# Local attention stages reordered: TensorE's work cut into pieces, PSUM banks reassigned, weight packs issued two periods earlier

**Profiler page.** One profiled execution on the slowest core, in us unless ns is written; L12 is line 12 of the kernel. 1 busy time (PEld: TensorE's weight loads), 2 busy tenths in 40 slices (PEclk: granted clock), 3 DMA queues, 4 the chain that ended last, 5 costly groups with the idle time before them and its releaser, 6 DMA issues. The chain is left out here.

```text
span 1180.8 us, 27532 instructions; the slowest of 8 cores (1160.0 to 1180.8 us)
## 1 busy us (share of the span) xinstructions
PE 934.5 (79%) x11457; PEld 747.6 (63%) x11457; DVE 802.3 (68%) x1639; ACT 608.9 (52%) x1376; POOL 594.2 (50%) x644
## 2 busy tenths in 40 slices
PE   6897668999888888887996699679878866867643
PEld 4675456878777777776776556556756645546532
DVE  3665566887688678776782454568834687588766
ACT  2542356777677667766675166358853511221131
POOL 2342276676677676766672045367721424476000
PEclk8898777888899889989997799869988987979875
DMA  7000011021211212122101300001024000000000
GB/s 248 2 1 1 1 49 56 20 69 38 87 38 54 72 37 85 41 72 58 30 24 60 121 25 1 1 14 25 19 79 176 1 0 1 1 1 1 1 0 9
DMA packets 12765, 47.79 MB, mean 40 GB/s; under 512 B 1696, under 2 KB 2720, under 8 KB 11744
## 3 DMA queue, kind: packets, MB, share of 16 engines
q1 hardware_dynamic: 12640, 46.02, 12.4%
HBM read 32.12 MB, written 0.26 MB: 27 GB/s over the span
## 5 line engine op out<-in xcount | busy, mean ns | idle before, releaser
L800 POOL TENSOR_TENSOR l0ffn_rotated<-l0ffn_rotated,l0ffn_r 128x1024 f32<-128x1024 f32 x48 | 113.7, 2369 | 54.1 <-DVE l0ffn_r L979 54.1
L1099 PE MATMUL ps<-l0ffn_wqkv_upper,l0ffn_hT 128*128 128x512 f32 x288 | 105.2, 449 | 20.8 <-DVE l0ffn_r L979 10.8
L806 POOL TENSOR_TENSOR l0ffn_rotated<-l0ffn_rotated,l0ffn_rn 128x1024 f32<-128x1024 f32 x48 | 106.1, 2210 | 3.3
L888 ACT ACTIVATE l0ffn_pr<-ps,l0ffn_negmax 128x64 f32<-128x64 f32 x384 | 81.0, 361 | 40.7 <-DVE l0ffn_negmax L1000 40.7
L1099 PEld LDWEIGHTS ps<-l0ffn_wqkv_upper,l0ffn_hT 128*128 128x128 f32 x288 | 54.6, 210 | 31.8 <-DVE l0ffn_r L979 11.7
L1124 PE MATMUL ps<-l0ffn_kT,l0ffn_qT 64*32 64x64 f32 x3072 | 43.2, 238 | 35.1 <-issue 35.1
L1159 PE MATMUL ps<-weights,l0ffn_aoT 128*128 128x128 f32 x384 | 62.4, 328 | 6.3 <-ACT l0ffn_aoT L899 4.8
L1124 PEld LDWEIGHTS ps<-l0ffn_kT,l0ffn_qT 64*32 64x32 f32 x3072 | 35.5, 111 | 49.5 <-issue 49.4
L311 PE MATMUL ps<-ones,ident 128*128 128x128 f32 x288 | 46.7, 339 | 24.6 <-DVE bn_st L258 24.6
L1159 PEld LDWEIGHTS ps<-weights,l0ffn_aoT 128*128 128x128 f32 x384 | 57.0, 235 | 9.5 <-issue 6.2
L971 DVE TENSOR_TENSOR l0ffn_rotated<-ps,l0ffn_tables_scaled 128x1024 f32<-128x1024 f32 x48 | 58.4, 1218 | 6.3 <-ACT l0ffn_squares L872 5.3
(11 more groups left out here) (478 smaller groups left out, 2820.2 us busy)
## 6 DMA issues: line engine op xcount, KB each, us to landing
l0ffn_values_shifted<-l0ffn_values SPq DMA_DIRECT2D x24, 384.0 KB, 3.5
weights<-in_l0ffn_mlp SPq DMA_DIRECT2D x6, 537.0 KB, 7.1
weights<-in_l0ffn_q SPq DMA_DIRECT2D x6, 512.0 KB, 5.2
weights<-in_l0ffn_k SPq DMA_DIRECT2D x6, 512.0 KB, 5.3
weights<-in_l0ffn_v SPq DMA_DIRECT2D x6, 512.0 KB, 5.2
weights<-in_l0ffn_out SPq DMA_DIRECT2D x6, 512.0 KB, 6.5
l0ffn_values_shifted<-l0ffn_values SPq DMA_DIRECT2D x18, 128.0 KB, 3.6
weights<-in_l2ffn SPq DMA_DIRECT2D x1, 2288.0 KB, 9.4
```

The source lines that it names most:

```text
L800: nc.gpsimd.tensor_tensor(rq[:, i % 2, x], rq[:, i % 2, x], r2[:, x], ALU.add).then_inc(*G(i, "rot", x))
L806: nc.gpsimd.tensor_tensor(v, v, rn[:, i % 2, x].unsqueeze(2).to_broadcast([P, H, E]), ALU.mult).then_inc(*G(i, "unit", x))
L888: last = nc.scalar.activation(pr[:, g * SPAN:(g + 1) * SPAN], s[:, g * SPAN:(g + 1) * SPAN], ACT.Exp, bias=nm[:, i % 2, g:g + 1])
L1099: last = nc.tensor.matmul(C.bank((Q, K, VALUES)[x] + hf), hT[:, part, at:at + P], w[:, col:col + 512], start=(k == 0), stop=(k == 2))
```

**Starting point.**

| what | us |
|---|---|
| median of 3 runs | 1178.58 |
| lowest and highest | 1174.35, 1193.57 |
| the profiled execution's own time | 1182.58 |
| its span on core 2, first to last instruction | 1180.8 |
| spans of the 8 cores | 1160.0 to 1180.8 |
| PE busy in the span (matmul, 11457 instructions) | 934.5 |
| PE weight loads (11457) | 747.6 |
| DVE, ACT, POOL busy | 802.3, 608.9, 594.2 |

**Computes.**

```
def _layer(x, wqkv, qs, ksc, wo, lg, lb, w1, b1, w2, b2):
    h = shift_token(x)                       # half the features come from the token before
    q, k, v = split(h @ wqkv)                # heads of 64
    q, k = l2norm(q) * qs, l2norm(k) * ksc   # then rotary_xpos
    o = local_attention(q, k, v)             # each window sees itself and the one before
    x = x + o @ wo
    h = layernorm(shift_token(x)) * lg + lb
    a, g = split(h @ w1 + b1)
    return x + (a * gelu(g)) @ w2 + b2
```

**Patch.** It keeps every computation and every instruction, and changes when and where they are done, for both local stages.

- TensorE: `project` is called by halves, `scores` by quarters behind a `scores_mask` of its own, `weigh_values` by quarters; the order of the period is new. Mix, shift and all that follows up to the sum with the attention's output move from item p-2 to item p-3.
- The banks are given out anew; with them come new waits (`turn_input` for the exponentials of item i-2, `turn_unit` of the queries for the last sines, `project` of the values for y of item p-3) and some leave.
- ScalarE, VectorE and GpSimd have new orders. GpSimd rotates both queries and keys of item p in period p.
- SP issues the q, k and v packs two places earlier and the out and mlp packs two places earlier, and waits for `weigh_values` of item i-2 before it overwrites the shifted values.

```
--- before.py
+++ after.py
@@ -142,15 +142,16 @@
 LOADS = {
...
               ("l0ffn_mlp_1", None)),
-    "l0ffn": dict(first=(), last=(("l1attn", "l0ffn_projected"), ("l1ffn", "l0ffn"),
+    "l0ffn": dict(first=[], last=(("l1attn", "l0ffn_projected"), ("l1ffn", "l0ffn"),
                                   *((f"l1ffn_{k}_{l}", "l0ffn") for l in range(DEPTH1) for k in LAYER_PACKS))),
...
 for _l in range(1, DEPTH0):
-    for _t, _k in enumerate("qkv"):
-        LOADS["l0ffn"][NT * (_l - 1) + _t] = ((f"l0ffn_{_k}_{_l}", f"l0ffn_split_{_k}_{_l - 1}"),)
+    for _t, _k in zip((-2, -1, 0), "qkv"):
+        LOADS["l0ffn"].setdefault(NT * (_l - 1) + _t if NT * (_l - 1) + _t >= 0 else "first", []).append(
+            (f"l0ffn_{_k}_{_l}", f"l0ffn_split_{_k}_{_l - 1}"))
 for _l in range(2, DEPTH0):
-    LOADS["l0ffn"][NT * (_l - 1) + 3] = tuple((f"l0ffn_{_k}_{_l}", f"l0ffn_{_l - 2}") for _k in ("out", "mlp"))
+    LOADS["l0ffn"][NT * (_l - 1) + 1] = tuple((f"l0ffn_{_k}_{_l}", f"l0ffn_{_l - 2}") for _k in ("out", "mlp"))
 class Common:
@@ -728,8 +729,8 @@
         layers.append(f)
-    Q, K, VALUES, QT, KT, SCORES, PT, O = 6, 0, 0, 6, 2, 2, 4, 4
-    YT, MIX, SHIFTED, HNT, GATE_UP, DOWN = 5, 5, 7, 4, 2, 6
+    Q, K, VALUES, QT, KT, SCORES, PT, O = 6, 2, 6, 2, 4, 4, 6, 0
+    YT, MIX, SHIFTED, HNT, GATE_UP, DOWN = 5, 1, 0, 0, 0, 7
...
     mask = S.sb("mask", [P, 2, P], BF16)
@@ -780,6 +781,8 @@
         for i in range(ITEMS):
...
             sp.wait_ge(*V.at(i, "values"))
+            if i >= 2:
+                sp.wait_ge(*PE.at(i - 2, "O"))
             sp.dma_start(vs[WIN:P, i % 2, :], vn[0:P - WIN, i % 3, :]).then_inc(moved[i % 2], 16)
...
                 sp.dma_start(vs[0:WIN, i % 2, :], vn[P - WIN:P, (i - 1) % 3, :]).then_inc(moved[i % 2], 16)
@@ -839,20 +842,18 @@
         nc.gpsimd.memset(hid[:, :, HC - 1, :], 1.0).then_inc(filled, 1)
...
         for p in range(ITEMS + 3):
-            if exists(p - 1):
-                rotated(p - 1, 1)
+            if exists(p + 1):
+                tables(p + 1)
             if exists(p - 2):
                 probs(p - 2)
-            if exists(p - 1):
-                unit(p - 1, 1)
-            if exists(p + 1):
-                tables(p + 1)
+            if exists(p - 3):
+                over_deviation(p - 3)
             if exists(p):
...
                 unit(p, 0)
-            if exists(p - 2):
-                over_deviation(p - 2)
+                rotated(p, 1)
+                unit(p, 1)
...
         def upper_part(l, x):
@@ -923,29 +924,28 @@
         eng.wait_ge(*before)
...
         for p in range(ITEMS + 3):
+            if exists(p - 3):
+                keep_out(p - 3)
             if exists(p):
...
                 upper_part(0, 2)
+            if exists(p - 1):
+                keep_queries(p - 1)
+            if p % NT > 0 and p // NT + 1 < DEPTH:
+                upper_part(p // NT + 1, p % NT - 1)
+            if exists(p):
+                square(p, 0)
+            if exists(p - 1):
+                keep_keys(p - 1)
+            if exists(p):
+                square(p, 1)
             if exists(p - 3):
                 keep_normed(p - 3)
-            if exists(p - 1):
-                keep_queries(p - 1)
-            if exists(p - 3):
                 gelu(p - 3)
-            if exists(p):
-                square(p, 0)
             if exists(p - 2):
                 keep_probs(p - 2)
-            if exists(p):
-                square(p, 1)
-            if exists(p - 1):
-                keep_keys(p - 1)
-            if p % NT > 0 and p // NT + 1 < DEPTH:
-                upper_part(p // NT + 1, p % NT - 1)
-            if exists(p - 2):
-                keep_out(p - 2)
             if exists(p - 1):
@@ -1049,6 +1049,8 @@
         nc.vector.memset(hT[64:P, :, 0:1].bitcast(F32), 0.0).then_inc(*V("pad"))
...
         for p in range(ITEMS + 3):
+            if exists(p - 1):
+                keep_values(p - 1)
             if exists(p - 2):
...
             if exists(p):
@@ -1057,48 +1059,51 @@
                 lower_part(0, 1)
...
                 eng.wait_ge(filled, FILLED)
+            if exists(p - 3):
+                add_attention(p - 3)
             if p >= 1 and (p - 1) % NT > 0 and (p - 1) // NT + 1 < DEPTH:
                 lower_part((p - 1) // NT + 1, (p - 1) % NT - 1)
-            if exists(p - 1):
-                keep_values(p - 1)
             if exists(p - 3):
-                hidden(p - 3)
+                moments(p - 3)
             if exists(p):
                 cosines(p, 0)
+            if exists(p - 3):
+                normalise(p - 3)
+            if exists(p):
                 sines(p, 0)
...
                 seed(p)
-                cosines(p, 1)
+            if exists(p - 3):
+                hidden(p - 3)
             if exists(p - 1):
                 maximum(p - 1)
-            if exists(p - 2):
-                add_attention(p - 2)
-            if exists(p):
-                sines(p, 1)
-            if exists(p - 2):
-                moments(p - 2)
             if exists(p - 3):
                 add_mlp(p - 3)
-            if exists(p - 2):
-                normalise(p - 2)
+            if exists(p):
+                cosines(p, 1)
+                sines(p, 1)
...
                 eng.wait_ge(*V.at(i - NT, "y"))
+            if i >= 2:
+                eng.wait_ge(*A.at(i - 2, "exp"))
             nc.tensor.transpose(ps[:, YT, 0:P], C.y[:, i % NT, :], C.ident[:, :]).then_inc(*PE(i, "yT"))
-        def project(i, x):
+        def project(i, x, hf):
             l, at = i // NT, i % NT * P
-            if begins(i):
+            if hf == HALVES:
+                return
+            if begins(i) and hf == 0:
                 eng.wait_ge(*V.at(l, "split", x))
...
+            col = x * INNER + hf * 512
+            for k, (part, w) in enumerate(((1, upper[:, l % 2]), (0, upper[:, l % 2]), (0, lower[:, l % 2]))):
+                last = nc.tensor.matmul(C.bank((Q, K, VALUES)[x] + hf), hT[:, part, at:at + P], w[:, col:col + 512],
+                                        start=(k == 0), stop=(k == 2))
+            if hf == HALVES - 1:
+                last.then_inc(*PE(i, "qkv", x))
...
             eng.wait_ge(*G.at(i, "unit", x))
@@ -1107,26 +1112,29 @@
                                            rq[:, i % 2, x, c * P:(c + 1) * P], C.ident[:, :])
...
-        def scores(i):
+        def scores_mask(i):
             t = i % NT
...
                                  mask[:, int(t > 0), :].unsqueeze(1).to_broadcast([P, 4, P]), start=True, stop=True)
...
+
+        def scores(i, s):
+            t = i % NT
...
+            if s == 3:
+                last.then_inc(*PE(i, "S"))
...
             eng.wait_ge(*G.at(i, "probs"))
@@ -1135,10 +1143,11 @@
                                            pr[:, h * P:(h + 1) * P], C.ident[:, :])
...
-        def weigh_values(i):
-            eng.wait_ge(*A.at(i, "pT"))
-            eng.wait_ge(moved[i % 2], moved_by[i])
-            for c in range(CH):
+        def weigh_values(i, part):
+            if part == 0:
+                eng.wait_ge(*A.at(i, "pT"))
+                eng.wait_ge(moved[i % 2], moved_by[i])
+            for c in range(part * CH // 4, (part + 1) * CH // 4):
...
                             last = nc.tensor.matmul(ps[r * E:(r + 1) * E, O + w, c * n + WIN * j:c * n + WIN * (j + 1)],
...
-            last.then_inc(*PE(i, "O"))
+            if part == 3:
+                last.then_inc(*PE(i, "O"))
...
             wo = layers[i // NT]["wo"]
@@ -1195,50 +1205,71 @@
         for p in range(ITEMS + 3):
...
                 turn_input(p)
+            if exists(p - 1):
+                eng.wait_ge(*V.at(p - 1, "sin", 1))
+                turn_unit(p - 1, 0)
+            if exists(p - 3):
+                mix_heads(p - 3)
+            if exists(p):
+                eng.wait_ge(*V.at(p, "hT"))
+                if p >= 1:
+                    eng.wait_ge(*V.at(p - 1, "values"))
+                project(p, 0, 0)
+            if exists(p - 3):
+                shift_tokens(p - 3)
+            if exists(p):
+                project(p, 0, 1)
+            if exists(p - 1):
+                if p == ITEMS:
+                    eng.wait_ge(*A.at(p - 2, "exp"))
+                turn_unit(p - 1, 1)
+                eng.wait_ge(*A.at(p - 1, "qT"))
+            if exists(p):
+                project(p, 1, 0)
+                project(p, 1, 1)
+            if exists(p - 1):
+                if p == 1:
+                    eng.wait_ge(filled, FILLED)
+                scores_mask(p - 1)
+                scores(p - 1, 0)
             if exists(p - 3):
...
             if exists(p - 1):
-                if p >= ITEMS:
+                scores(p - 1, 1)
+            if exists(p - 3):
+                gate_and_up(p - 3)
+            if exists(p - 2):
+                if exists(p):
+                    eng.wait_ge(*V.at(p, "sin", 0))
+                elif p == ITEMS:
+                    eng.wait_ge(*V.at(p - 1, "values"))
```

(49 more changed lines are left out.)

32 lines of the change are left out of this document (12 added, 20 removed).

**Effect.** Faster: a run takes 3.3% less time than it did.

The changed kernel took 1140.32 us (median of 4 runs, 1139.44 to 1173.64) where the kernel before took 1180.74 beside it: ratio 0.967, 95% interval 0.962 to 0.973. Forecast: 1148, own range 1134 to 1163. The profiled execution's slowest core was core 7, with a span of 1138.5 us.

The account below looks back on a forecast made before the run. TensorE's instruction-fetch halts (35.1 us) and 20.6 us periods in l0ffn were taken as the bound. Steady part -35, filling -2, emptying -1, second stage +7: -31 from 1182.6 gives 1151.6; the median lay 4.0 lower, so 1148, range 1134 to 1163.

Parts of the forecast that it names:

- The halts: TensorE's instruction-fetch waits at the first local stage's scores: 2 us left of 35, ends 0 and 18.
- the emptying: End of the first local stage: turn_probs of item 23 held back 3 us, 4.4 of halts leave; -1, ends -4 and +4.
- The period: First local stage, start to start: 17.8 us, 18.25 with lower_part, mean 18.1, closed by turn_input waiting for the exponentials.
- TensorE's work in a period: First local stage: TensorE's matmuls and transposes summed to 16.0 us a period at full clock, with no instruction added.
- lower_part: VectorE operation in 15 of 24 first-stage items, mean 2.7 us; such periods take 18.25 us instead of 17.8.
- the term +16: First local stage, core 2: about seven periods at granted clock 0.81 cost 2.3 us more each, 16 in all.
- rival A: Denser matmuls hold the clock at 0.81 through the first local stage, periods 20.4 us, total about 1179 us; chance 0.21.
- Packs: Earlier weight-pack loads, for which ScalarE waited 27.3 us before line 860: worth 0, ends 0 and -10.
- The second stage: l1ffn, 8 items: 0.8 us more in each of 5 periods and 3 for its emptying; +7, ends -4 and +14.
- B: Half of the first local stage's 35 us of halts stays: +16 us, total time 1164 us; chance 0.14.
- C: New waits drop TensorE to 1.2 GHz in most first-stage periods: 20.9 us a period, total 1192 us; chance 0.13.
- D: The first local stage's loop through the exponentials closes sooner: 17.1 us a period, total 1127 us; chance 0.06.

Follow-up runs that it names:

- experiment 3: The kernel before with ten more small f32 matmuls ahead of the first attention stage; 1189.3 us in a single execution.
- experiment 2: The changed kernel with mask and all scores moved behind turn_probs, directly before the value products, both in one piece; 1236.9 us, ratio 1.048.
- experiment 1: The changed kernel with its four score pieces joined where the first stood, and its four value pieces likewise; 1191.9 us, ratio 1.010.
- experiment 7: The kernel before with packs loaded earlier, and value copies and packs issued only after the same item's scores; 1143.3 us, ratio 0.967.
- experiment 8: The changed kernel with one unused 128x1024 ScalarE copy ahead of the exponentials in l0ffn; 1147.9 us in a single execution.
- experiment 9: The changed kernel with the last item's probabilities, values and mix pulled ahead in the last but one period of l0ffn; 1149.3 us, ratio 0.968.
- experiment 4: The kernel before with the new, earlier list of pack loads alone; 1159.5 us, ratio 0.985.
- experiment 5: The changed kernel with the old list of pack loads; 1189.2 us, ratio 1.000.
- experiment 6: The kernel before with SP holding value copies, and packs behind them, until the same item's scores are done; 1305.1 us, ratio 1.105.

**Why the forecast came near, and which steps failed.**

**The halts: right.** 35.1 us became none in the 21 periods of every core, and 0.5 to 2.2 in the emptying. Experiment 3 shows the cause (the place in the program), experiment 2 that nearness of the two runs of small matmuls brings them back. The blocks of 128 matmuls with their loads come out of the counts in experiment 3. The Trainium skill ("Runtime: NRT & Kernel Launch", Instruction fetch mechanics) has blocks of 256 instructions, which agrees; its "mostly hidden" doesn't hold for these halts, and the prediction was right to weigh the 35.1 us higher. But the pieces are not what removes them: in experiment 1 they are whole and the halts stay away. Scores and values had to be set apart; the cutting pays for handovers. My walk had this in it as a schedule and never priced it: a run without the pieces I held equal to one with them.

**The period: 17.93 for 18.1, with the wrong thing closing it.** Step by step in the period above (zero is 347.45): keys turned at 5.2 (I had 5.1), mask 7.4 (7.6), first quarter 8.0 (8.1), gate and up 9.2 (8.9, and 9.3 with its wait), turn_probs 10.7 (10.65), first value quarter 12.9 (12.9), exponentials done 17.55 (17.8). So far the walk was right. The term that failed is "TensorE's work in a period", 16.0: it is 17.35 here. Of the 1.35 that are missing, 1.0 lies behind the first value quarter, where values, down and value projection take 5.04 us and my sum had 4.0. There a value quarter takes 0.60 us (360.34 to 360.94) where a quarter of 1.9 is 0.48, down 0.86 for 0.64, and half a projection 0.89 for 0.73: the price of switching between small and large matmuls, which I put at nothing. In the old order TensorE's own work at clock 1.00 is 16.45 a period (experiment 7), in the new one 17.2, though no instruction was added. The period of the earlier trace rows less its four waits would have said 17.1, near the 17.35 partly by chance. So turn_input doesn't wait for the exponentials, though I had it so. That the number still came near is luck in part: the wait that I put in TensorE's place ends 0.4 us before TensorE is done, and experiment 8 shows that slowing ScalarE by 1.0 costs a third of it.

**lower_part: no longer period, wrong.** I took 2.7 us for it and 0.45 more for the period that has one (18.25 for 17.8). From the sixth on, the periods lie between 17.89 and 18.19, with one or without. It takes 1.32 on average now. The two timelines of VectorE and GpSimd around one, before, core 2:

```profile
355.84 2.95 DVE L955 TENSOR_TENSOR l0ffn_wqkv_lower<-weights,l0ffn_wqkv_upper 128x1024 fp32r<-128x1024 f32 x1
```

```profile
355.79 1.92 POOL L825 TENSOR_TENSOR l0ffn_pr<-l0ffn_pr,l0ffn_rec 128x1024 f32<-128x1024 f32 x1
357.65 2.89 POOL L806 TENSOR_TENSOR l0ffn_rotated<-l0ffn_rotated,l0ffn_rn 128x1024 f32<-128x1024 f32 x1
```

and after, core 2, where GpSimd does the short tables beside it; the second tables row has no lower_part beside it:

```profile
348.75 1.22 DVE L955 TENSOR_TENSOR l0ffn_wqkv_lower<-weights,l0ffn_wqkv_upper 128x1024 fp32r<-128x1024 f32 x1
```

```profile
348.83 1.72 POOL L799 TENSOR_TENSOR l0ffn_tables_scaled<-weights 128x256 f32<-128x256 f32 x1
366.77 0.73 POOL L799 TENSOR_TENSOR l0ffn_tables_scaled<-weights 128x256 f32<-128x256 f32 x1
```

Beside each other VectorE took 2.95 for 1.22, or GpSimd 1.72 for 0.73. In the rows one engine pays and not both: the one that started second ends about as much later as the first still had to run. Where VectorE's began 0.05 us after a GpSimd instruction of 1.90 us it took 2.95; in two periods of the kernel before, with 0.42 and 0.52 us of such an overlap left, it took 1.50 and 1.60. GpSimd's `unit`, next in line, then took 2.89 for 1.90. The Trainium skill ("GPSIMD Engine Reference", Specifications) says that GpSimd contends with instructions of VectorE that have two SBUF inputs; this one has, and the trace agrees. So a duration from the old order held the old neighbour in it.

**The clock: the term +16 wasn't there.** The seven periods at 0.81 were carried over from core 2 as if they belonged to the program. In the profiled execution no core had them. This is the largest miss, and larger than the 8 us by which the forecast lay too high. Its price of 2.3 us a period and rival A stand (experiment 9), as an event of an execution.

**Packs: 0 with ends 0 and -10, too narrow.** They were worth 18 to 20 us in the kernel before (experiment 4) and some 40 under the new order (experiment 5: ratio 1.000 where the changed kernel has 0.967). My reason, that little of ScalarE's 27.3 us ended in a TensorE wait, missed that packs landing in the dense part lengthen the halts too. The sum lost nothing by it, as the walk had the packs in time.

**Filling, emptying, second stage.** Filling -1.4 for -2. For the emptying I had -1. It took 63.0 to 63.3 us on cores 0, 3 and 4, where the mean granted clock in it was 0.92 to 0.95, 66.0 on 2 and 6 (0.87), and 70.0 on 1, 5 and 7 (0.805), with some 15 us of waits on each. The kernel before took 63.5 to 63.9 on cores 0, 2 and 7 at 0.81. So at the same clock the new order takes 6 us more there, and the clock, which in part of it is at the 1.2 GHz level, decides how much of this shows; neither was priced. The second stage was +7 on core 7 as forecast, though 0.7 of it lies in the periods and 6.3 in the emptying, where I had 4 and 3; on core 2 it was 3.8. At about the same clock (0.82, before 0.83) the 6.3 are 3.1 more of waits and 3.1 more of own work.

**Rivals.** A didn't come in the profiled execution, B fell (no issue in the 21 periods), C fell (no 0.50 in the steady part), D fell (17.93, not 17.1). The errors partly cancelled: against the terms for core 2, the 0.81 stretch gave 16, the period 4 and the leftover halts 2 more than forecast, while emptying, second stage and the step between took 1 (core 2) to 8 (core 7) back.

**Open.** In experiment 7 halts are 12.4 us shorter and own work 10.1, which goes with the clock that no longer drops; no run changes the one without the other, so how much of the second follows from the first isn't shown. How much of the 0.8 us a period of longer own work comes from the pieces and how much from the order isn't either. What decides on 0.81 in an execution stays open.

**What to carry to other kernels.**

Count the engine's work in a period as the period less its waits, before walking a new order, put a price on each switch between small and large matmuls, and take durations of VectorE and GpSimd with what runs beside them. Where halts named "issue" follow long runs of tiny matmuls, first move DMA traffic away from them: one wait on the issuing queue and weight loads two places earlier got as much here as the rewrite. The wait alone made the kernel 10% slower, as it held up the weights (experiment 6). When an order is rebuilt, its weight loads move with it, or they eat the gain; and a stage with few items may be better off with the old order.

**What the runs showed of the hardware, unexpected.**

- Forty more instructions ahead of the first attention stage moved 16 halts by exactly 20 matmuls each (experiment 3).
- In the kernel before, all 25 halts of the stage fit one count modulo 128 matmuls (experiment 3).
- VectorE and GpSimd beside each other: 2.95 us for 1.22, 1.72 for 0.73, and the one that starts second pays.
- The same matmuls in small pieces between large ones: a group of 32 value products 0.60 us for 0.48, six of 128x128 0.86 for 0.64.
- Two cores of a die at granted 0.81 while the other two had 0.97 or more: cores 2 and 3 in one kernel's execution, 0 and 1 in another's, where it cost 17 us (experiment 9), and 4 and 5 in a third (experiment 2).
